# Neighbourhood attention and mixture of experts on one core: projections contracted as 128 + 64 features, and the shared stage's first band put among the last attention tiles

## The edit

**Projections.** The 192 features are contracted as 128 + 64. The 64-feature tail of the transposed band lies in both halves of the partitions (`normalize` writes features 128 to 191 a second time, `a_xn` is 256 wide), the tail weights on one half each, so tails on the lower and the upper rows can run side by side. The last four heads of Q and of K become one product group (Q in output rows 0 to 63, K in 64 to 127). ACT takes them out in four activations of 64 rows instead of two of 128.

**Order in stage A.** PE: main products of band n, transposes of n+1, tails of n. DVE: `stats(n+2)`, K main, three `v_add`, `normalize(n+2)`. ACT: `xnT_out(n+1)` first. V has three PSUM banks. 15 of the small loads are issued by ACT instead of SP; POOL's memset of `wo_sb` comes first and one of `vst` is gone.

**Stage C.** PE, ACT and DVE take the eight chunks of band 0 between the last steps of tiles 33 to 35; SP issues `load_x(0)` and `load_x(1)` before `tile_out(32)`. Routing moves one band later: `scores_to_pairs` in band 1, `pairs_to_rows` in band 2.

```diff
# SP
+            sp.dma_start(ident_sb[:], ident).then_inc(s_ident, 16)
+            for rows, at0 in ((wqk[:, 0, :, :], 0), (wqk[0:32, 1, :, :], 96)):
...
+                for g, lo, hi, to in ((0, 0, 128, 0), (1, 192, 320, 0), (2, 128, 192, 0), (2, 320, 384, 64)):
+                    sp.dma_start(w_m[at0:at0 + n, g, to:to + hi - lo], wide_w[:, lo:hi]).then_inc(s_w, 16)
...
-            for m in range(NT - 4, NT):
-                tile_out(m)
...
+            for c in range(3):
+                sp.wait_ge(b_xTst[c], 32)
+                sp.wait_ge(b_x2st[c], 16)
             load_x(0)
             load_x(1)
+            tile_out(NT - 4)
+            sp.wait_ge(b_V, 4 * NBATCH)
+            load_x2(0)
+            for m in range(NT - 3, NT):
+                tile_out(m)
# POOL
+            nc.gpsimd.memset(wo_sb[:, :, :], 0.0).then_inc(s_wo, 1)
...
+            for n in range(NB):
                 root_a(n)
# ACT
+            def last_heads(n):
...
+                for k in range(2):
+                    nc.scalar.activation(
+                        q_T[64 * k:64 * k + 64, 2, n * BAND:(n + 1) * BAND].rearrange(
+                            "p (c r x) -> p r c x", c=SIDE // 8, x=8),
+                        ps[0:64, 4, 0:BAND].rearrange("p (r c x) -> p r c x", c=SIDE // 8, x=8), ACT.Identity,
+                        bias=q_bias[0:64, 1, k:k + 1], scale=q_scale[0:64, k:k + 1])
+                for k in range(2):
+                    ins = nc.scalar.activation(k_T[64 * k:64 * k + 64, 1, PADT + n * BAND:PADT + (n + 1) * BAND],
+                                               ps[64:128, 4, 0:BAND], ACT.Identity, bias=b_qk[64:128, 2:3])
...
             for n in range(NB):
...
                 if n + 1 < NB:
                     xnT_out(n + 1)
...
+                act.wait_ge(a_gps, 3 * n + 1)
+                q_out(n, 0)
+                q_out(n, 1).then_inc(a_qev, 1)
+                act.wait_ge(a_gps, 3 * n + 3)
+                last_heads(n).then_inc(a_qev, 1)
...
+            silus(0, 4)
+            xn2T_out(NT - 2)
+            silus(4, 6)
+            xn2T_out(NT - 1)
+            silus(6, 8)
+            act.wait_ge(r_sub, 1)
+            nc.scalar.activation(rt[1][:], rt[0][:], ACT.Exp).then_inc(r_exp, 1)
+            silus(8, 8 * NB)
# DVE
             for n in range(NB):
+                if n + 2 < NB:
+                    stats(n + 2)
+                dve.wait_ge(a_gps, 3 * n + 2)
+                nc.vector.tensor_scalar(k_T[:, 0, PADT + n * BAND:PADT + (n + 1) * BAND], ps[:, 3, 0:BAND],
+                                        b_qk[:, 1:2], None, ALU.add).then_inc(a_kev, 1)
...
                 v_add(n, 0)
                 v_add(n, 1)
...
                 v_add(n, 2)
+                if n + 2 < NB:
+                    normalize(n + 2)
...
+            chunk(0)
+            chunk(1)
+            add_x(NT - 1)
+            logits_out(NT - 3)
+            row_stats(NT - 1)
+            for q in range(2, 6):
+                chunk(q)
+            logits_out(NT - 2)
+            chunk(6)
+            chunk(7)
+            logits_out(NT - 1)
             dve.wait_ge(b_lg, NT)
...
             take(route, 2)
+            add_z(0)
+            band(1, route, 3)
+            band(2, pairs_to_rows(), 4)
# PE
             for n in range(NB):
                 pe.wait_ge(a_xnTev, n + 1)
...
+                    pe.wait_ge(a_qev, 2 * n - 1)
+                group_main(n, 0)
...
                     pe.wait_ge(a_kev, n)
+                group_main(n, 1)
...
+                    pe.wait_ge(a_qev, 2 * n)
+                group_main(n, 2)
+                for s in range(3):
+                    if n:
+                        pe.wait_ge(a_vev, 3 * n - 2 + s)
...
+                    v_main(n, s)
                 if n + 1 < NB:
                     transpose_x(n + 1)
...
+                group_tail(n, 0, lo)
+                group_tail(n, 1, hi)
+                group_tail(n, 2, lo)
+                v_tail(n, 0, hi)
+                v_tail(n, 1, hi)
+                v_tail(n, 2, lo)
...
+            two_chunks(0, 0)
+            project(NT - 1)
+            gate(NT - 3)
+            two_chunks(0, 2)
+            token_T(NT - 2)
+            two_chunks(0, 4)
+            gate(NT - 2)
+            token_T(NT - 1)
+            two_chunks(0, 6)
+            gate(NT - 1)
             pe.wait_ge(b_lg, NT)
...
+            down(0)
```

More of the change, by code:

```diff
@@ L487, in _ @@
             nc.gpsimd.memset(a_v[:, :, :, :], 1.0).then_inc(s_ones, 1)
-            root_a(0)
             nc.gpsimd.memset(zeros[:], 0.0).then_inc(s_zero, 1)
[L490 to L493, removed]
+            nc.gpsimd.memset(wo_sb[:, :, :], 0.0).then_inc(s_wo, 1)
+            nc.gpsimd.memset(o_n[:, :, :, :], 0.0).then_inc(s_wo, 1)
             for at0 in (0, PADT + T):
                 nc.gpsimd.memset(k_T[:, :, at0:at0 + PADT], 0.0).then_inc(s_kpad, 1)
[L496 to L499, removed]
+            for n in range(NB):
                 root_a(n)
@@ L550, in _ @@
             pool.wait_ge(a_kev, NB)
[L551 removed]
+            pool.wait_ge(a_qev, 2 * NB)
             windows(0)
@@ L669, in xT_out @@
                 nc.scalar.copy(xn2T[:, m % 3, :, :], ps[0:96, 7, 0:256]).then_inc(b_xT, 1)
-            for turn in range(NBATCH + 11):
+            for turn in range(NBATCH + 3):
                 if turn < NBATCH:
@@ L678, in _, with silus @@
                 if turn % 3 == 2 and 0 <= turn // 3 - 3 < NT:
[L679 to L685, removed]
+                    xn2T_out(turn // 3 - 3)
+            def silus(lo, hi):
+                for q in range(lo, hi):
                     act.wait_ge(c_a, q + 1)
@@ L944, in take, with chunk, add_z @@
                     step(ins)
[L947 to L955, removed]
+            def chunk(q):
+                dve.wait_ge(c_silu, q + 1)
+                dve.wait_ge(c_b, q + 1)
+                v.tensor_tensor(s_h[:, q % 8, :], s_sg[:, q % 2, :], ps[:, 2 * (q % 3) + 1, 0:BAND],
+                                ALU.mult).then_inc(c_h, 1)
+            def add_z(n):
                 for s in range(3):
@@ L1030, in group_mm, with group_main, group_tail @@
[L1030 to L1037 removed]
+            def group_main(n, g):
+                mm(ps[:, 2 + g, 0:BAND], w_m[:, g, :], a_xnT[:, n % 2, 0, :], start=True, stop=False)
+            def group_tail(n, g, half):
+                mm(ps[:, 2 + g, 0:BAND], w_t[half, g, :], a_xnT[half, n % 2, 1, :], start=False,
+                   stop=True).then_inc(a_gps, 1)
@@ L1158, in _ @@
             scores(0)
-            for turn in range(NBATCH + 11):
+            for turn in range(NBATCH + 1):
                 t, k = turn // 3, turn % 3
```

257 lines of the change are left out of this document (127 added, 130 removed).

## The computation

```python
x = x + attention(layernorm(x, 1e-6))     # 12 heads of 16, window 7 x 7, plus 16 register keys
t = t + experts(layernorm(t, 1e-5))       # 16 experts of 512, top 2, plus one shared of 1024

# attention
qkv = x @ qkv_w.T + qkv_b
scores = q @ concat(k, reg_k) / 4         # masked outside the 7 x 7 window
o = softmax(scores) @ concat(v, reg_v)
return o @ out_w.T + out_b
# experts
s = softmax(x @ gate_w.T); topw, topi = top_k(s, 2)
y = sum over the two experts of topw * (silu(x @ w1[e].T) * (x @ w3[e].T)) @ w2[e].T
z = (silu(x @ sw1.T) * (x @ sw3.T)) @ sw2.T
return y + z
```

## Where the time went without the edit

| what | value |
|---|---|
| median of 3 runs | 1215.55 us (1208.58 to 1224.61) |
| the profiled execution, its own time | 1212.77 us |
| its span, first to last instruction | 1210.9 us |
| mean granted TensorE clock | 0.974 of full |
| PE, PEld busy | 91%, 74% |
| DVE, ACT, POOL busy | 41%, 35%, 41% |

### Its profile

One profiled execution on the slowest core, in us unless ns is written; L12 is line 12 of the kernel. 1 busy time (PEld: TensorE's weight loads), 2 busy tenths in 40 slices (PEclk: granted clock), 3 DMA queues, 4 the chain that ended last, 5 costly groups with the idle time before them and its releaser, 6 DMA issues. The chain is left out here.

```text
span 1210.9 us, 34287 instructions
## 1 busy us (share of the span) xinstructions
PE 1104.8 (91%) x13078; PEld 891.3 (74%) x13078; DVE 493.0 (41%) x1248; ACT 419.3 (35%) x949; POOL 492.5 (41%) x746
## 2 busy tenths in 40 slices
PE   2799889999999996989999999999999999999990
PEld 2566566777776774656677677799999999999990
DVE  2344377777777775562222222222222222222220
ACT  0234477777777774111111111122222222222210
POOL 2101235545545543016665100055545555555542
PEclk9899799999999998999999999999999999999995
DMA  2353423333333333012222412488888888888854
GB/s 71 104 179 98 137 74 122 111 118 123 109 118 122 110 118 87 22 33 60 60 64 83 125 60 66 160 222 230 217 222 221 217 226 213 224 218 223 217 138 130
DMA packets 111172, 164.98 MB, mean 136 GB/s; under 512 B 14984, under 2 KB 84312, under 8 KB 110824
## 3 DMA queue, kind: packets, MB, share of 16 engines
q1 hardware_dynamic: 91960, 142.68, 37.4%
q0 software_dynamic: 19056, 20.14, 10.6%
HBM read 130.91 MB, written 35.34 MB: 137 GB/s over the span
## 5 line engine op out<-in xcount | busy, mean ns | idle before, releaser
L603 POOL DMA_INDIRECT acc_dram<-ys,lists x87 | 137.6, 1582 | 282.0 <-DVE ys L989 142.2
L656 ACT ACTIVATE probs<-ps,nmax 128x212 f32<-128x212 f32 x432 | 165.6, 434 | 89.1 <-DVE nmax L788 86.4
L982 DVE TENSOR_TENSOR m_h<-m_sg,ps 128x512 f32<-128x512 f32 x87 | 59.9, 688 | 288.6 <-ACT m_sg L702 288.6
L1267 PE MATMUL ps<-xa,w13r 128*128 128x128 f32 x1392 | 169.7, 275 | 0.3 <-ACT xa L696 0.3
L1267 PEld LDWEIGHTS ps<-xa,w13r 128*128 128x128 f32 x1392 | 162.3, 192 | 0.5 <-issue 0.5
L1186 PE MATMUL ps<-c_x,sw13a_sb 64*128 64x384 f32 x768 | 145.7, 491 | 8.8 <-DVE s_h L952 4.5
L788 DVE TENSOR_REDUCE nmax<-ps 128x1 f32<-128x212 f32 x324 | 126.4, 446 | 56.1 <-PE ps L1092 56.0
L1283 PE MATMUL ps<-w_sb,m_h 128*128 x696 | 136.4, 339 | 0.0
L689 ACT ACTIVATE s_sg<-ps 128x384 f32<-128x384 f32 x96 | 47.1, 491 | 241.4 <-PE ps L1186 237.1
L1105 PE MATMUL ps<-ident_sb,probs 128*98 128x128 f32 x864 | 117.9, 280 | 12.9 <-ACT probsT L663 12.2
L702 ACT ACTIVATE m_sg<-ps 128x512 f32<-128x512 f32 x87 | 52.0, 597 | 219.1 <-PE ps L1272 209.1
(11 more groups left out here) (121 smaller groups left out, 1326.7 us busy)
## 6 DMA issues: line engine op xcount, KB each, us to landing
w13r<-in_w13a SPq DMA_DIRECT2D x87, 512.0 KB
w13r<-in_w13b SPq DMA_DIRECT2D x87, 256.0 KB
vst<-v_dram SPq DMA_DIRECT2D x144, 147.0 KB
v_dram<-a_v SPq DMA_DIRECT2D x12, 576.0 KB, 3.4
w_sb<-in_w SPq DMA_DIRECT2D x8, 768.0 KB, 5.9
xn_dram<-xn SPq DMA_DIRECT2D x36, 128.0 KB
a_x<-in_x SPq DMA_DIRECT2D x12, 288.0 KB, 3.9
x_p<-in_x SPq DMA_DIRECT2D x36, 96.0 KB
```

Of the source, the lines that this page charges most:

```text
L603: nc.gpsimd.indirect_dma_start(acc_dram, bass.IndirectOffsetOnAxis(ap=lists[:, j, 0:1], axis=0), ys[:, j % V8, :], None, compute_op=ALU.ad ...
L656: nc.scalar.activation(probs[:, batch % 2, r, :], ps[:, r, 0:NKEY], ACT.Exp, bias=nmax[:, batch % 2, r:r + 1]).then_inc(b_exp, 1)
L1267: mm(ps[:, g + k, 128 * f:128 * (f + 1)], w13r[:, j % RING, k, 128 * f:128 * (f + 1)], xa[:, j % 2, 0:128], start=f == 0, stop=False, skip ...
```

## Timing with the edit

The edit saved 1.1% of the run time.

The changed kernel takes 1197.59 us in the median of 14 runs (1192.24 to 1214.18); the kernel before, run beside it on the same chips, 1212.7. The ratio is 0.9885, with a 95% interval of 0.9859 to 0.991: 1.2% faster, clear of no change but within the 2% band. The prediction was 1198 us.

The account below looks back on a forecast made before the run. PE was busy 91% of the span, but stage A's load loop was taken to bind after the change. 1212.8 - 5.4 (stage A) - 11.9 (stage C) = 1195.5 us, plus 2.8 for the median: 1198 us, range 1180 to 1212.

Parts of the forecast that it names:

- PE's saving: Stage A: PE's work falls from 7.7 to 5.1 us a band, 31 us over 12 bands if nothing else held it.
- the load loop: Stage A: V addition, SP's load issue, landing, statistics, K main, V additions; taken to bind at 7.4 us a turn.
- PE about 60% busy: Sign in stage A that the prediction is right, beside DVE waiting mostly for a_x's DMA and turns near 7.4.
- The value tiles in SP's queue: Stage A: tile loads ahead of load_band(5), (6), (7) delay them; three turns cost 12.8, 11.7 and 11.7 us.
- Band 6: Stage A: the turn behind the three with tile loads, after idle at a low clock, takes 8.9 us.
- ACT's chain: Stage A: one PSUM bank per group makes ACT's path 7.1 us a band, 5.9 if half-wide activations cost half.
- the first rival: Loads don't bind: ACT's chain sets 7.1 us a turn, stage A ends at 115, total 1184 us; 20%.
- The start: Stage A: early memset lets band 2's load issue at 25.8 instead of 41.50 us; `v_add(1,2)` ends at 41.8.
- The last two bands: End of stage A: no statistics, follow ACT's chain, 13.0 us; K of the last heads out at 129.5.
- The clock: Rival: low clock holds through stage A, turns of 10.8 us, 1215 by the profile, 1218 by the median; 8%.
- Stage C: Band 0 starts among the last tiles, at 470.4 instead of 484.27; band 2 ends at 555.1; gain 11.9 us.
- band 0 brings nothing: Rival in stage C: `c_x` late or interleaved steps block each other, only stage A's 5 us stay, 1210 us; 12%.

Follow-up runs that it names:

- e1: Changed kernel with each band's load issued one band earlier, before the wait to store V; 1182.8 us, ratio 0.9774 to the kernel before.
- e3: Changed kernel with the last heads' main product moved behind V's mains and the next band's transposes on PE; 1199.7 us, ratio 0.9899.
- e4: Changed kernel with both the load issued one band ahead and the last heads' main product late; 1172.6 us, ratio 0.9732.
- e2: Changed kernel with the attention tile loads issued ahead of V's store in SP's queue; 1190.3 us, ratio 0.9825.
- e6: Kernel before with only the change's stage C part, projections and stage A untouched; 1199.8 us, ratio 0.9913.
- e5: Kernel before with only the memset of `wo_sb` and `o_n` moved first on POOL; 1203.0 us, ratio 0.9914.
- e10: The changed kernel again, unedited, measured on the same chip as e7 and e8; 1196.6 us, ratio 0.9874.
- e7: Kernel before with the early memset and the change's stage C part, without the new projections and stage A order; 1189.9 us, ratio 0.9774.
- e8: Changed kernel with load one band ahead, tile loads ahead of V's store, and last heads' main product late; 1178.7 us, ratio 0.967.

## Looking back

### Why the prediction was right

**The number, and the luck in it.** The forecast for an execution like the profiled one was 1195.5 us; it took 1197.66, 2.2 more, mostly because stage A gained 3.65 and not 5.4 us. The 2.8 us that were then added for the median, from three runs of the kernel before, were not there: over 14 runs its median was 1212.7, that of the profiled execution. The two errors met, and 1198 came within half a microsecond of 1197.59 by luck. The forecast gain was 17.5 us (1.4%), the measured one 15.1 (1.2%). What was right is the mechanism, part by part:

**PE's saving and the load loop.** The prediction said that PE would need 5.1 us a band instead of 7.7 and that the loop through SP's queue would hold the turn at 7.4. Measured were 7.2 (7.18, 7.23 and 7.19). e1 breaks that loop alone and e3 the rival's alone: e1 ends stage A 16.3 us earlier, e3 nothing. The forecast that DVE would wait 3 us or more in each of the bands was a little high; the steady waits are 2.7 to 3.0. PE's 5.1 us was a little low: at the full clock it was busy 5.5 us a turn in e4 and 6.0 of the 7.2 in after, where before it was busy all of the 8.0 that were priced at 7.7. So the sign *PE about 60% busy* held in the stretch with tiles (28.2 of 46 us) and not in the steady one (24.9 of 29).

**The value tiles in SP's queue.** Forecast 12.8, 11.7 and 11.7; measured 12.7, 12.7 and 12.4. (The terms as printed add up to 12.7, 11.6 and 11.6.) The last two were sized by a landing of 4.3 us beside the tiles, which took 5.0 and 5.2; the first, sized by 4.7, took 5.3 but was issued earlier than summed. e2 gives 14.0 us back in these three and the turn behind them by order alone (46.2 to 32.2 us), with the same data moved. Band 6 took 8.4 for 8.9.

**ACT's chain.** Its upper bound was right: a pair of half-wide activations takes 1.34 or 1.17 us beside 1.23 for a pair over all rows. The Trainium skill, "ScalarE: Activation LUTs", by whose rule the time hangs on the elements per row, agrees with these rows. The chain as a whole is 7.1 us, as e1's turns show, so the first rival, 7.1 us a turn and an end at 115, is what e1 made of this kernel: it ended at 115.05. In the steady turns the two stood 0.1 us apart; the rival's gain lay in the turns with tiles.

**The start.** v_add(1,2) was to end at 41.8 and ended at 41.7, but two terms behind it were off and met: band 2's load was issued at 27.24 instead of 25.8, since the twelve issues of weights took 6.96 us where about 5.5 stood in the sum, 3.97 for the six of before and 1.5 for six more (they took 0.52 and 0.71 us each, where the plain ones took 0.43):

```profile
2.33 4.13 SPq L341 DMA_DIRECT2D w_m<-in_wqk  x8
...
6.50 2.83 SPq L345 DMA_DIRECT2D w_t<-in_wqk  x4
...
27.24 0.43 SPq L331 DMA_DIRECT2D a_x<-in_x  x1
```

In the turn of band 1 only PE's first products came at the double price (2.93 us for two mains, 1.53 at the full clock); V's mains took 1.37 for 1.14 and the transposes 0.82 as ever. So it wasn't PE that set this turn but the load, which DVE waited for 2.74 us: 7.5 us, where 8.9 had been put down.

**The last two bands: the term that was mis-sized.** 13.0 us were forecast from V of band 9 to the last K copy; it took 14.4, so that the copy came at 131.25, not 129.5. The step let the transposes begin 1.4 us after V, behind the normalization. But the third main product of band 10 waited for the last heads of band 9 until 117.73, and the transposes came behind it at 119.46. These are the rows of after:

```profile
117.73 0.91 PE L1070 MATMUL ps<-a_xnT,w_m 128*128 128x384 f32 x2 [0.72 <-ACT k_T L661]
...
119.46 0.82 PE L1065 MATMUL ps<-ident_sb,a_xn 128*128 128x128 f32 x6
```

e3 takes just this wait away, and the last part shrinks from 14.4 to 13.2 us. Of the 1.75 us by which the last copy came late, these are 1.4; the other 0.35 is what remains of 1.6 more in the tiles' turns, 1.1 less in the four behind them and 0.1 less at the start. That is why stage A gained 3.65 and not 5.4.

**The clock.** The rival feared 0.50, the lower level of 1.2 GHz, through stage A. In fact the mean granted clock was 0.76 to 0.81 in the stretch with 8 us waits for the load. In the steady turns, with a wait of 2.8 us each, it was 1.00 (2.4 GHz) from 96 to 131 us; the 0.94 of the row of 88 to 117 lies wholly before 96 (0.80 there), right behind the last of the long waits. In e4, where the loads are ahead, it was 1.00 from 40 us on. The pattern that the Trainium skill tells of in "TensorE: Matmul & The Clock Gate", section "HAM oscillation — how this bites in real kernels", is there in the tiles' turns, where PE's first mains behind the wait took 2.93 us for 1.53, but these turns came out at the lengths of a sum without any price for it: PE had slack in them (busy 28.2 of 46 us).

**Stage C.** 11.9 forecast, 11.7 measured; e6 shows it independent of the rest. Less stage A's measured 3.65 us, the forecast has the first chunk at 466.75 and band 1 at 494.45; they came at 466.54 and 494.54. Bands 1 and 2 took 28.1 and 28.9 us (28.1 and 28.95 forecast). The rival *band 0 brings nothing* is out.

**Parts against the whole.** The total hid an exchange that the prediction had not separated. Of its parts, the memset and stage C give 9.1 and 11.7 us by e5 and the trace; the new projections with their order cost 5.4 us of stage A (131.38 against e5's 125.96), or 3.4 by the two kernels of one sitting (e10's 130.06 against e7's 126.64). The prediction booked the start and PE's saving in one sum and so never said that the start alone was worth more than the whole change to stage A. With the orders mended the same projections are worth 22 us of stage A (e8's 104.68 against e7's 126.64).

### What to carry to other kernels

Before an engine is made cheaper, write down the other circles that a turn goes through, each with its length: here PE's 7.7 us of products went down by a third, and behind them stood 7.2 (the load through SP's queue), 7.1 (ACT) and 6.1 us (the one bank), so that each cut paid only to the next. Don't issue a load behind a store that waits for the computation, where it can go ahead: one band ahead cost a line here and gave 16.3 us of stage A. And measure the parts of a change one by one: a gain of 1.2% was here the sum of two good parts and one that cost.

### What the runs showed that was not expected

Stage D has the same instructions in all these kernels, but from its first product to the end of the span it took 423.4 us in e4, 428 to 431 in most, 440.0 in e2, 446.9 in e1 and 449.8 in e6. In e1, the waits from 770 us on show PE's weight loads held up by the gathered rows. The same wait is there in e6 (16.7 us), and not among the nine largest of that stretch in e2 and e4:

```profile
PEld ps L1332 <- DMA xg<-xn_dram,lists: 16.8, 22, 1.6
```

PE was busy 109.9 of the 120 us from 1020 to 1140 us there, 114.8 in e2 and all 120 in e4. This spread is larger than most effects of stages A and C, which is why those were read from positions in the traces. What delays the gathers in some executions was not tried, and e2's 10 us more are not explained by this wait.
